# Idle products in the marks, two groups side by side at a block's start, first weights loaded table by table

**Profiler page.** How to read it: one execution, slowest core, us unless ns; L and a number is a source line. 1 busy time by engine, 2 the same in 40 slices (tenths; PEclk the granted TensorE clock), 3 DMA queues, 4 the chain that set the end, 5 groups by cost and what they waited for, 6 DMA issues and landing times.

```text
span 2629.7 us, 31627 instructions
## 1 busy us (share of the span) xinstructions
PE 2515.6 (96%) x11598; PEld 1976.0 (75%) x11598; DVE 1260.9 (48%) x2433; ACT 782.0 (30%) x1372; POOL 1354.6 (52%) x1078
## 2 busy tenths in 40 slices
PE   6679799999999999999999999999999999999798
PEld 3248587887888878878788888878787888777586
DVE  7785768233332452463101001445454447777775
ACT  4551230211202122213111112333333334455442
POOL 6888888788777000001777200443443426566576
PEclk7569899999999999999999999999999999999799
DMA  6653532355412341363322223555555545567744
GB/s 207 173 124 57 127 33 33 63 126 125 72 33 63 126 155 58 142 206 124 123 80 80 80 79 110 174 161 160 163 161 161 164 132 170 153 201 207 184 132 123
DMA packets 186524, 331.74 MB, mean 126 GB/s; under 512 B 73080, under 2 KB 73960, under 8 KB 186374
## 3 DMA queue, kind: packets, MB, share of 16 engines
q1 hardware_dynamic: 102038, 236.92, 26.9%
q0 software_dynamic: 84160, 92.80, 18.1%
q10 hardware_dynamic: 176, 0.06, 0.0%
HBM read 241.10 MB, written 88.56 MB: 125 GB/s over the span
## 4 chain that ended last, share of the span: by engine, by line
PE 86%; DVE 8%; DMA 2%; issue 2%; ACT 1%; POOL 1%; DVEq 0%; SPq 0%; ACTq 0%; POOLq 0%
PE bank L1048 86%; DVE same L1348 2%; DMA land<-atab 1%; DVE wide L1475 1%; DVE partial L1449 1%; DMA raw<-in_L_gnn_weight 1%; DVE split L1625 1%; DVE acc L1609 1%; DVE acc L1522 1%; DVE before L1352 0%; DVE hT_lo L1466 0%; DMA msg<-ytab,row_r 0%; ACT diag L860 0%; ACT wide L908 0%; ACT key_row L868 0%
## 5 line engine op out<-in xcount | busy, mean ns | idle before, releaser
L1048 PE MATMUL bank<-wide,hT_hi 128*128 128x512 f32 (+1 forms) x5440 | 1705.7, 395 | 32.4 <-DVE wide L1475 27.7
L1048 PEld LDWEIGHTS bank<-wide,hT_hi 128*128 128x128 f32 (+1 forms) x5440 | 1002.3, 186 | 271.5 <-DVE wide L1475 20.7
L1048 PE MATMUL bank<-wide,hT_lo 128*128 128x512 f32 (+1 forms) x2720 | 1066.1, 392 | 0.0
L830 POOL DMA_INDIRECT msg<-ytab,row_r x352 | 404.3, 1149 | 619.4 <-DVE split L1625 374.6
L1048 PEld LDWEIGHTS bank<-wide,hT_lo 128*128 128x128 f32 (+1 forms) x2720 | 506.7, 186 | 118.8
L1475 DVE TENSOR_TENSOR wide<-raw,wide 128x512 fp32r<-128x512 f32 x272 | 186.8, 703 | 507.4 <-ACT wide L908 507.1
L920 ACT ACTIVATE stage<-bank 128x512 f32<-128x512 f32 (+1 forms) x180 | 107.7, 598 | 675.5 <-PE bank L1048 667.9
L964 ACT ACTIVATE split<-msg,inv_r 128x512 fp32r<-128x512 f32 x352 | 247.5, 719 | 167.1 <-PE bank L1048 145.5
L795 POOL DMA_INDIRECT atab<-cnt_a,idx x157 | 262.9, 1674 | 55.5 <-issue 55.2
L1609 DVE TENSOR_TENSOR acc<-bank,acc 128x512 f32 x176 | 121.7, 691 | 320.8 <-PE bank L1048 320.0
L1625 DVE SCALAR_TENSOR_TENSOR split<-msg,inv_r,split 128x512 fp32r<-128x512 f32 x352 | 262.3, 745 | 11.2 <-ACT split L964 11.0
(11 more groups left out here) (192 smaller groups left out, 1622.5 us busy)
## 6 DMA issues: line engine op xcount, KB each, us to landing
ytab<-stage SPq DMA_DIRECT2D x144, 256.0 KB, 2.5
raw<-in_L_gnn_weight SPq DMA_DIRECT2D x128, 256.0 KB, 5.2
counts_raw<-atab SPq DMA_DIRECT2D x30, 640.0 KB, 4.3
land<-atab SPq DMA_DIRECT2D x30, 640.0 KB
x<-acc SPq DMA_DIRECT2D x27, 512.0 KB, 4.9
atab<-zeros SPq DMA_DIRECT2D x20, 640.0 KB
wtab<-zeros SPq DMA_DIRECT2D x2, 4096.0 KB, 18.2
raw<-wtab SPq DMA_DIRECT2D x32, 256.0 KB, 4.0
```

Of the source, the lines that this page charges most:

```text
L830: pool.indirect_dma_start(out=msg[:, i % MSG_SLOTS, :], out_offset=None, in_=ytab[half], in_offset=bass.IndirectOffsetOnAxis(ap=row_r[:, t ...
L1048: return nc.tensor.matmul(o, l, r, start=start, stop=stop, **kw)
```

**Old kernel.**

- time, median of 3 runs: 2633.14 us (2630.36 to 2633.71)
- profiled execution: 2631.51 us, span 2629.7 us
- PE busy: 2515.6 us (96%)
- DVE / ACT / POOL busy: 1260.9 / 782.0 / 1354.6 us
- scatters into wtab, POOL: 132, 1618 ns of issue each
- DVE share of the chain that ended last: 8%

**Reference program.**

```python
# layer 0: the edges' weights make a sparse 1024 x 1024 matrix
W = zeros(1024, 1024).at[src, dst].add(edge_weight);  x = x + h @ W.T + bias
# layer 1: two sage layers
mean = segment_sum(h[src], dst) / max(deg, 1)
h = relu(h @ W_self0 + mean @ W_neigh0 + b0);  out = h @ W_self1 + mean(h) @ W_neigh1 + b1
# layer 2: gcn
out = relu(segment_sum((h @ W)[src] * norm, dst) + b)
# layer 3: 8 relations, and a gate
u = h @ root + bias + sum_r(mean_r @ weight[r])
z = concat([u, h]) @ w_gate + b_gate;  out = tanh(u) * z + h * (1 - z)
```

**Modification.** Every quad's sums are preceded on PE by four products of 128x512 on constant data into a bank that nothing reads. In the blocks from `neigh0` to `gate_x` (but the first of them), the first eight places run two groups: their k 0 to 3, then k 4 to 7. Evictions follow the place at which a group ends, and the splits of k 4 to 7 move one place back. Each row tile of the first weights is loaded from one table as soon as that table's scatters are in, then from the other; the counts likewise. The splits of the seventh row tile stand three tiles earlier on DVE, and the second half of the last block's weights is loaded one tile earlier.

```diff
+PAIRED = range(EDGE_GROUPS // TILES + 1, GATE_U // TILES)
+PAIR_ORDER = [(0, 0), (0, 1), (1, 0), (1, 1), (0, 2), (0, 3), (1, 2), (1, 3)]
+def part_at(place):
+    q, at = divmod(place, PARTS * TILES)
+    if q in PAIRED and at < len(PAIR_ORDER):
+        return TILES * q + PAIR_ORDER[at][0], PAIR_ORDER[at][1]
+    return divmod(place, PARTS)
+TAKE_AT = {_p + 1: part_at(_p)[0] for _p in range(PARTS * EDGE_GROUPS, PARTS * GATE_U) if part_at(_p)[1] == PARTS - 1}
...
-    if n == 0 and 2 < q < len(BLOCKS) and part < 3 and group not in SUMS_AT:
-        return [KF * q + k for k in ([4], [5, 6], [7])[part]]
+    if n == 0 and 2 < q < len(BLOCKS) and group not in SUMS_AT:
+        return [KF * q + k for k in (([], [4], [5, 6], [7]) if q in PAIRED else ([4], [5, 6], [7], []))[part]]
...
+FILL = 4
...
+            def load_rows(k):
+
                 for i in range(TABLES):
-                    sp.wait_ge(added[name][i], counts_then[i])
+                    wait_quads("w", k, i)
+                    for half in range(2):
+                        j = 2 * k + half
+                        if j >= SLOTS and i == 0:
+                            sp.wait_ge(*wide_free(j - SLOTS))
+                        sp.dma_start(raw_part(j, 1 - i), wtab2[i][P * k:P * k + P, HALF * half:HALF * half + HALF]).then_inc(raw_in[slot(j)], 16)
...
-                wait_quads("w", k)
-                load_wide(2 * k)
-                load_wide(2 * k + 1)
+                load_rows(k)
...
-                if j == TILES + 2:
+                if j == TILES + 1:
                     for k in range(4, KF):
                         load_wide(KF * (len(BLOCKS) - 1) + k)
...
+            def keep_busy():
+
+                for _ in range(FILL):
+                    mm(banks[2][:, :], ones_b[:, :], values[:, 0:512], True, True)
+
             def sum_equal(q, b):
 
+                keep_busy()
                 pe.wait_ge(same_ready, q + 3)
...
-                    wide_group(group, [2 * part, 2 * part + 1])
+                    now, its_part = part_at(p)
+                    wide_group(now, [2 * its_part, 2 * its_part + 1])
...
             for n in range(TILES):
                 take_edge(1, n)
-            for half in range(2):
-                split_edge(2 * 6 + half)
+                if n == TILES - 3:
+                    for half in range(2):
+                        split_edge(2 * 6 + half)
```

More of the change, by code:

```diff
@@ L108 @@
         ADD_NO["edge", EDGE_AT[_p - 1] // 2] = len(ADD_NO) + 1
-    if _p % PARTS == 0 and ROOT < _p // PARTS <= GATE_X:
-        ADD_NO["root", _p // PARTS - 1] = len(ADD_NO) + 1
+    if ROOT <= TAKE_AT.get(_p, 0) < GATE_X:
+        ADD_NO["root", TAKE_AT[_p]] = len(ADD_NO) + 1
 assert len(ADD_NO) == 2 * PAIRS + GATE_X - ROOT
@@ L599, in _, with wait_quads @@
                     sp.dma_start(edge_tab.rearrange("(p c) o -> p (c o)", p=P), zeros[:, 0:EDGE_TILES + 4]).then_inc(edge_filled, 16)
-            def wait_quads(name, n):
-                counts_then = [sp.value_load(quads_to[0:1, i, n:n + 1], min_val=16, max_val=landed(i, QUADS)) for i in range(TABLES)]
+            def wait_quads(name, n, i):
+                count_then = sp.value_load(quads_to[0:1, i, n:n + 1], min_val=16, max_val=landed(i, QUADS))
+                sp.wait_ge(added[name][i], count_then)
+            def load_rows(k):
                 for i in range(TABLES):
-                    sp.wait_ge(added[name][i], counts_then[i])
+                    wait_quads("w", k, i)
[4 more added lines that the diff above has]
+                        sp.dma_start(raw_part(j, 1 - i), wtab2[i][P * k:P * k + P, HALF * half:HALF * half + HALF]).then_inc(raw_in[slot(j)], 16)
             def load_wide(j):
@@ L609, in load_wide @@
                     sp.wait_ge(*wide_free(j - SLOTS))
[L610 to L614, removed]
                 (name, r, half), k = BLOCKS[j // KF], j % KF
@@ L628, in load_counts @@
                 if a == 0:
-                    wait_quads("a", d)
+                    wait_quads("a", d, 0)
                 if a == 1 and d == 0:
@@ L634, in load_counts @@
                 sp.dma_start(counts_raw[:, d % 2, :, :].rearrange("p s d -> p (s d)"), atab2[0][d]).then_inc(counts_in[d % 2], 16)
+                if a == 0:
+                    wait_quads("a", d, 1)
                 if a or d:
@@ L692, in _ @@
                 load_wide(EDGE_TABLE_TILES + k)
-            wait_quads("w", KF - 1)
-            load_wide(LAST_K)
-            load_wide(LAST_K + 1)
+            load_rows(KF - 1)
             for n in range(TILES):
@@ L1014, in _ @@
                 group, part = divmod(p, PARTS)
-                if part == 0 and EDGE_GROUPS < group <= GATE_U:
-                    take(group - 1)
+                if p in TAKE_AT:
+                    take(TAKE_AT[p])
                 if part == 0 and group in SUMS_AT:
@@ L1203, in _ @@
             turn_edges()
+            pe.wait_ge(consts, 10)
+            pe.wait_ge(keys_ready, 1)
             cast(0, 0)
@@ L1712, in _ @@
                     add_edges(EDGE_AT[p - 1] // 2)
[L1713 to L1716, removed]
+                if ROOT <= TAKE_AT.get(p, 0) < GATE_X:
+                    add_root(TAKE_AT[p])
+                if EDGE_GROUPS <= TAKE_AT.get(p, 0) < REL:
+                    take(TAKE_AT[p])
                 if part == 0 and group < GATE_U:
```

**Effect.** Faster: a run takes 0.95% less time than it did.

The changed kernel takes 2607.20 us (2606.14 to 2608.77, 4 runs) against 2632.39 us (4 runs of the kernel before): a ratio of 0.9905, 95% interval 0.9888 to 0.9923, or 25.2 us less. The profiled execution took 2608.08 us, span 2606.3 us.

What follows compares the result with a forecast made beforehand. TensorE was taken to bound the kernel nearly everywhere (busy 2515.6 of 2629.7 us), but POOL's scatter queue the end of the marks' stage. First weights 10, blocks 7 and last load 4 gave 21 us: 2612 us, 2601 to 2626 in 8 of 10 cases.

Steps and rivals of the forecast that it cites:

- late weight splits at the start of blocks: In the blocks: two groups side by side cover nearly all of PE's 8.4 us of waits for weight splits, 7 us.
- Half of the last block's weights, loaded one tile earlier: In the last block: the load goes out some 5 us sooner, against a 5.1 us PE wait, gaining 4 us.
- The idle products and the clock in the marks: In the marks: four idle products per quad restore the clock from 0.65 and 0.52; marks end 10 to 25 us sooner.
- the last scatter into the weight tables: After the marks: POOL starts it at 277.35, the load follows at 280.27 whatever PE does; this queue becomes the wall.
- The end of the first layer: Eighth row tile of the first weights: DVE's summing starts near 285 instead of 294.51, gaining 10 us.
- loading by table: Loads of the first weights from the weight tables: gives at most one us more.
- The way to a slower kernel: In the marks: clock stays low, idle products add 40 us, about 2655 us; slower by over 0.2% given 0.07.
- the two terms of the blocks and the last load: Paired groups in the blocks, 7 us, and the last block's load one tile earlier, 4 us.
- the term of the first layer: Summing of the first weights' last row tile on DVE starts sooner: 10 us of the forecast gain.

**Why the prediction was right, and where it was not.**

The change was forecast at 2612 us, 21 us less in a range of 2601 to 2626; it took 2607.2, 25.2 us less. The time lay in the range, but the terms of the sum were off in both directions and partly cancelled.

- **Main cause: late weight splits at the start of blocks.** Running a block's first two groups side by side over halves of k was sized at 7 us, since PE's listed waits for these splits came to 8.4 us. With this part alone the kernel took 2616.38 us against 2630.18, 13.8 us less, over half of the gain. The mechanism was right, the term half its size: a wait costs more than it lists. Behind the longest one, 3.25 us at 1251 us, the granted clock was 0.57 of full over the next 8 us, near the lower of its two levels, and the stretch of 60.4 us around it shrank to 54.3 us once the wait was gone, 6.2 us in all. The Trainium skill, "TensorE: Matmul & The Clock Gate", section "HAM oscillation — how this bites in real kernels", describes such a case: a wait for data re-throttles the array, and the next tile starts cold. This trace agrees for the longest wait. The clock isn't the whole of it: the shorter waits from 1694 to 2452 us, 5.2 us in sum, cost 8.7 us at a granted clock of 1.00, and the cause of that difference stays open.
- **Half of the last block's weights, loaded one tile earlier.** Sized at 4 us from a wait of 5.1 us. Alone it gave 7.6 us (2622.58 us against 2630.18). Behind the wait PE ran at a clock of 0.62 for 5.5 us. The mechanism was right, the term missed the slow stretch.
- **The idle products and the clock in the marks.** That they bring the clock back was right: 0.65 and 0.52 became 1.00 and 0.88. The Trainium skill, "TensorE: Matmul & The Clock Gate", section "Part 1: The HAM clock gate", puts it as "the default state is throttled, and activity releases the throttle", and the marks agree: work that nobody reads raised the clock. That the marks would then end 10 to 25 us sooner failed. The first load behind them moved by 1.9 us, from 168.18 to 166.31, no more than kernels with unchanged marks differ by (167.60 to 169.75). DVE was busy 80 of 100 us there before and 81 after, which points to DVE and ACT, not PE, as what sets most of the pace. The new wait for the keys ahead of the first cast delayed POOL's first scatter by 2.9 us, and the last scatter into the weight tables, which the forecast held fixed at 277.35 us whatever PE does, started at 281.87. The kernel without idle products and without that wait took 2606.45 us, no more than the change with both. With the wait placed behind the first cast the passes end 3.3 us sooner than without idle products, and the time is 2604.98 us.
- **The end of the first layer.** Forecast: the last row tile of the weights is summed 10 us sooner, near 285 us, that reaches the end, and loading by table gives at most 1 us of it. It was summed at 287.70 in place of 294.51 us, 6.8 us sooner, and not because of shorter marks: loads by table and the earlier split of the seventh row tile, without idle products, already end the passes 5.3 us sooner. Then a second step was missed altogether. The change also put a wait between the two loads of each pair of counts, and the lead shrank from 6.8 to 2.8 us by 637 us. With the counts loaded as before, and all else of the change kept, it is 7.8 us there and the kernel takes 2602.37 us, 4.8 us less than the change. Loads by table and the moved split, alone, gave 2.1 us by the medians, not clear of zero, and a lead of 4.2 us at 1244 us in the trace; the change has a lead of 3.6 us there. So of the 10 us some 2 to 4 arrived.
- **The way to a slower kernel** (the clock doesn't come back and the products stretch the marks by 40 us) didn't happen. Its price was 2655 us, but 40 us more and 11 us less than 2633 us make 2662; the forecast gave no term for the 7 us between them.

The parts measured alone, 13.8 + 7.6 + 2.1 = 23.5 us and nothing for the idle products, add up to the change's 25.2 us within its interval of 20 to 29 us. That the forecast came so near is in part luck: the two terms of the blocks and the last load were 10 us too small together, and the term of the first layer 6 to 8 us too large.

**What to carry to other kernels.**

Price a wait of PE by the time until its clock is full again, not by the wait that is listed: here 3.25 us cost 6.2 and 5.1 cost about 7. Short waits cost more than they list even at the full clock, here 8.7 us for 5.2. Before raising an engine's clock ask which engine sets the pace of that stage, and place any new wait behind the work that others are waiting for. A "load this as soon as its part is ready" can slow a chain through one landing buffer: two parts that finish together are better waited for together.

**What the hardware showed that was not expected.**

Four products per quad that nobody reads raised the granted clock from 0.52 to 0.88 over 100 us, with PE busy 71.5 us of them in place of 66.8: the added work was nearly paid by the faster rest. In the tail of the edge sums, where PE is busy 32 of 44 us, the clock stays at 0.61 to 0.62 in both kernels.

A wait much shorter than the 3.25 us one already lowered the clock. In the sums of the first counts 20 products of 128x512 took 4.8 us behind waits of PE of 0.8 to 1.5 us, at a granted clock of 1.00, and 6.4 us behind waits of 1.9 to 2.3 us, at 0.73.
